# One max-estimate unit issued ahead of the scores of its step in a fused attention kernel

**Profile.** The page is one execution under the profiler, slowest core; times in us unless marked ns, Lnnn a source line. Parts: engine busy times, 40 slices in busy tenths (PEclk is TensorE's granted clock), DMA queues, the critical chain, the costliest instruction groups (busy, mean ns, idle before and its releaser), DMA issues. The chain is left out here.

```text
span 8275.6 us, 186132 instructions
## 1 busy us (share of the span) xinstructions
PE 7194.5 (87%) x73814; PEld 3174.4 (38%) x73814; DVE 5928.9 (72%) x12851; ACT 4930.4 (60%) x9814; POOL 2510.3 (30%) x2443
## 2 busy tenths in 40 slices
PE   5999999768999996777589999999998759999979
PEld 2333333343333333344334444444444523333335
DVE  3888888637999986666556666666665439998855
ACT  3777887626888883333245555555554228888852
POOL 4222222032222110333334444545444232112200
PEclk9999999988999998777779999999999659999989
DMA  3334334104433421000100000000000133344310
GB/s 84 80 93 98 87 80 97 36 17 96 96 87 79 92 63 33 12 13 12 49 10 7 8 7 8 7 8 7 6 4 18 47 69 86 77 95 96 86 29 13
DMA packets 318099, 412.61 MB, mean 50 GB/s; under 512 B 56341, under 2 KB 237861, under 8 KB 317240
## 3 DMA queue, kind: packets, MB, share of 16 engines
q1 hardware_dynamic: 315704, 400.18, 21.0%
q10 hardware_dynamic: 1536, 0.53, 0.0%
HBM read 225.41 MB, written 174.66 MB: 48 GB/s over the span
## 5 line engine op out<-in xcount | busy, mean ns | idle before, releaser
L668 ACT ACTIVATE a_probs<-scores_ps 128x512 f32<-128x512 f32 (+2 forms) x5248 | 2821.1, 591 | 356.6 <-PE scores_ps L586 263.1
L727 DVE TENSOR_REDUCE a_unit_max<-bank 128x1 f32<-128x512 f32 x3072 | 2003.9, 683 | 180.9 <-PE bank L573 145.8
L603 PE MATMUL bank<-a_probs,a_v_sb 128*9 128x256 f32 (+1 forms) x20992 | 1614.5, 379 | 29.6 <-ACT a_out_sb L675 20.4
L1267 ACT ACTIVATE cross_probs<-scores_ps 128x512 f32<-128x512 f32 (+1 forms) x1792 | 869.0, 571 | 771.2 <-PE scores_ps L1164 771.2
L1347 DVE TENSOR_REDUCE cross_unit_max<-bank 128x1 f32<-128x512 f32 x1536 | 1006.3, 687 | 319.3 <-PE bank L1150 316.1
L1434 POOL TENSOR_TENSOR cross_added<-cross_probs 128x1024 f32<-128x1024 f32 x384 | 902.3, 2350 | 942.9 <-PE bank L1197 853.6
L586 PE MATMUL scores_ps<-a_stack 64*128 64x256 bf16 (+1 forms) x10496 | 1131.1, 275 | 60.2 <-ACT a_probs L668 56.2
L727 DVE TENSOR_REDUCE a_unit_max<-scores_ps 128x1 f32<-128x512 f32 x1536 | 1049.8, 683 | 171.0 <-PE scores_ps L573 153.8
L573 PE MATMUL bank<-a_stack 63*128 63x512 bf16 (+2 forms) x3413 | 1040.3, 372 | 7.6 <-DMA a_stack<-a_stack_dram 2.0
L586 PEld LDWEIGHTS scores_ps<-a_stack 64*128 64x128 bf16 (+1 forms) x10496 | 373.4, 96 | 990.3 <-ACT a_probs L668 831.7
L796 POOL CAST a_parts<-a_qk 128x512 bf16<-128x512 f32 (+3 forms) x240 | 125.5, 523 | 1885.5 <-ACT a_qk L687 1804.7
(11 more groups left out here) (417 smaller groups left out, 10458.6 us busy)
## 6 DMA issues: line engine op xcount, KB each, us to landing
a_stack_dram<-a_parts SPq DMA_DIRECT2D x288, 400.2 KB, 4.1
a_stack<-a_stack_dram SPq DMA_DIRECT2D x256, 348.2 KB, 8.0
a_stack<-a_stack_dram SPq DMA_DIRECT2D x128, 444.2 KB, 10.0
a_ctxT<-in_ctxT SPq DMA_DIRECT2D x48, 400.2 KB, 4.8
a_stack_dram<-a_parts SPq DMA_DIRECT2D x288, 64.0 KB, 2.4
a_stack_dram<-a_parts SPq DMA_DIRECT2D x96, 128.0 KB, 2.5
f_x<-x_after_dram SPq DMA_DIRECT2D x32, 256.0 KB, 3.8
x_after_dram<-a_res SPq DMA_DIRECT2D x48, 128.0 KB, 4.4
```

The lines of the kernel that those rows point to most:

```text
L603: ins = pe.matmul(out_bank[32 * h:32 * h + V8, q0:TOK], v[0:n, e.t, 4 * e.g + h, :], A.probs[0:n, held, o + q0:o + TOK], start=(e.t == 0), ...
L668: act.activation(by_pair(A.probs[0:n, b, a * 512:(a + 1) * 512])[:, :, q0:TOK], by_pair(score_bank[(2 * e.i + a) % 3][0:n, :])[:, :, q0:TO ...
L727: ins = dve.tensor_reduce(unit_max[:, e.g % 2, qt, 2 * a + j, c:c + 1], bank[:, 0:e.s.chunks[c][1]], AX.X, ALU.max)
L1267: act.activation(probs[0:n, b, h, 0:m, :].rearrange("p m q -> p (m q)"), score_bank[h][0:n, 0:m * TOK], ACT.Exp, scale=scale).then_inc(S[" ...
```

**Old kernel.**

| | before |
|---|---|
| time, median of 3 (lowest to highest) | 8267.75 us (8264.18 to 8277.31) |
| profiled execution, its own time | 8277.31 us |
| its span | 8275.6 us |
| busy of the span: PE / DVE / ACT / POOL | 87% / 72% / 60% / 30% |
| exponentials, L668, two to a step | 5248, 2821.1 us busy, 356.6 us idle before them |
| 2100 to 2900 us (inside layer 1's attention): PE busy | 771.61 us |
| the same stretch: DVE, ACT busy | 726.31, 681.34 us |
| the same stretch: granted TensorE clock | 1.00 |

**Computes.**

```python
Q = (x @ Wq.T).reshape(B, xN, NUM_HEADS, HEAD_DIM)
KV = (z @ Wkv.T).reshape(B, zN, 2, NUM_HEADS, HEAD_DIM)
K = KV[:, :, 0]
V = KV[:, :, 1]
attn = jnp.einsum('bqhd,bkhd->bhqk', Q, K) * SCALE
attn = jax.nn.softmax(attn, axis=-1)
O = jnp.einsum('bhqk,bkhd->bqhd', attn, V).reshape(B, xN, DIM)
return O @ Wo.T
```

**Change tried.** In the plan of `segment8` the first unit of a step stands ahead of the step's scores and the second behind them; before, both stood behind. All engines follow the plan, but ScalarE has no part in units. Nothing is computed differently, and no bank or semaphore changes.

```diff
     plan = [Ev("begin")]
     for n in range(max([end - 1] * with_core + [LAG8 - 1] + list(at) + list(units_at)) + 1):
         units = units_at.get(n, [])
+        plan += units[0:1]
         if with_core and n < end:
             plan.append(Ev("scores", s=steps[n][0], g=steps[n][1], t=steps[n][2], i=cur * end + n))
-        plan += units[0:2]
+        plan += units[1:2]
         i = n - LAG8
         if with_core and LAG8 <= n < end or with_tail and n < LAG8:
             plan.append(Ev("pv", s=steps[i][0], g=steps[i][1], t=steps[i][2], i=cur * end + i, nxt=i < 0))
```

**Estimate beforehand.** It took TensorE as nearly full in the attention stages (771.61 of 800 us). 2624 steps x 0.16 us = 420 us, less some 50, gave about +370 us: 8640 us, between 8400 and 8820 us.

**Outcome.** The edit cost 0.88% of the run time.

| | before | after |
|---|---|---|
| time, median | 8269.35 us (4 runs, 8264.18 to 8277.31) | 8347.03 us (4 runs, 8323.68 to 8351.48) |
| ratio to before | | 1.0088, 95% interval 1.0066 to 1.0108 |
| first to last exponential, layer 0 | 1454.6 us | 1487.8 us |
| the same, layer 1 | 1180.7 us | 1203.5 us |
| the same, layer 3 | 1181.4 us | 1204.9 us |

The kernel became slower by 78 us, 30 ns for each of its 2624 steps, where 370 us were forecast. It lies in the three stages with the changed order: they lost 33.2, 22.8 and 23.5 us, 79.5 in sum, while all the rest of the two profiled executions differs by 9 us the other way. (The stage lengths are taken from the start times of the exponentials in the trace.)

A forecast was written before the change was run, and what follows sets the result against it.

The forecast's parts named there:

- The step of the prediction that failed: Attention steps: even and odd unit stream side by side; scores between them idle half the rows, about 0.21 us TensorE a step.
- 420 us less some 50: All 2624 steps at 0.16 us, less steps whose units already start apart because a bank came free late: about +370 us.
- The term that was mis-sized: Net TensorE loss per attention step: 0.16 us where the ScalarE loop is tight, up to 0.21 where side jobs bind.
- the forecast loss of pairing: Attention steps: units streaming singly, one ahead of the scores and one behind, add about 0.21 us of TensorE each step.
- that floor: ScalarE's least time for an attention step: two exponentials, about 1.19 us, against steps of 1.42 us.
- The idle 0.47 us ahead of the scores: Before the next scores' weight load: pv streaming, not a gap for the first unit; true room about 0.04 us.
- The way to the other side: Scores' lower half overlaps the unit, single units feed VectorE evenly; a third of ScalarE's 356.6 us idle vanishes: 8150 us; faster 0.10.

**Why the direction was right and the size wrong.**

**What the change costs.** It makes the kernel 78 us slower (8269.35 to 8347.03 us, ratio 1.0088). The main cause is a loop of two engines, TensorE and ScalarE, made longer on one side of the array. TensorE may start a step's scores only when ScalarE has finished the first exponential of the step before, and that exponential starts when the upper rows of the array have delivered their scores. The unit (the matmul of 512 keys for the maximum) that now stands ahead of the scores uses these upper rows. With only the halves of the two units exchanged, so that the unit ahead uses the lower rows, the kernel took 8261.83 us, 0.9999 of before, and the loss was gone. The same exchange in the old order changed nothing that could be measured (ratio 1.0008). TensorE's clock plays no part in layers 1 and 3, where it was granted in full in both kernels.

**How the loop reads in the trace.** In the timeline of the kernel before, in a step that nothing else holds up, the scores' weight load, the exponentials and the next scores' load:

```profile
2646.38 0.12 PEld L586 LDWEIGHTS scores_ps<-a_stack 64*128 64x128 bf16 x4 [0.17 <-issue]
...
2646.87 2.23 ACT L668 ACTIVATE a_probs<-scores_ps 128x512 f32<-128x512 f32 x4 [0.41 <-PE scores_ps L586]
...
2647.52 0.12 PEld L586 LDWEIGHTS scores_ps<-a_stack 64*128 64x128 bf16 x4 [0.47 <-ACT a_probs L668]
```

From the scores' load it is 0.49 us to the first exponential, 0.60 for it, 0.05 back: 1.14 us. And in the kernel after, with the unit just ahead at 2643.32:

```profile
2643.32 0.39 PE L574 MATMUL bank<-a_stack 63*128 63x512 bf16 x1
2643.36 0.14 PEld L587 LDWEIGHTS scores_ps<-a_stack 64*65 64x65 bf16 x3
...
2644.03 2.24 ACT L669 ACTIVATE a_probs<-scores_ps 65x512 f32<-65x512 f32 x4 [0.23 <-PE scores_ps L587]
...
2644.67 0.13 PEld L587 LDWEIGHTS scores_ps<-a_stack 64*128 64x128 bf16 x4
```

0.67 us to the exponential, in a quarter of the steps 0.70, and round in 1.31 us. 0.70 less 0.49 is 0.21 us, the 512 columns of the unit at 2.4 GHz. Before, 1% of the 2624 steps had 0.60 to 0.76 us between the scores' load and the first exponential; after, 38% did. With the halves of the units exchanged 25% did, nearly all of them at 0.60 us.

**The step of the prediction that failed.** It held that the even and the odd unit fit into a step only because they stream side by side, that with the scores between them each leaves half of the rows idle, and that a step so gains 0.16 to 0.21 us of TensorE, 420 us less some 50. Behind it stood the premise that matmuls of the two halves start in the order of the program. The trace shows the lower half going ahead of an upper half that is still streaming, and in such a step it is 0.55 us from the first weight load of scores and units to that of pv (the product with V), before and after. Over all blocks with two units the shortest tenth stands at 0.54 and 0.55 us; three quarters took up to 0.65 us before and up to 0.75 us after, so a longer block does occur, but not in every step. The Trainium skill, TensorEngine Tiling (Array Packing), Key Properties, states that tiles operate independently and load weights and multiply in parallel; for the starts the trace agrees, with an odd unit in the lower rows that began 0.10 us ahead of upper scores that stand before it in the program. The semaphore increments that tell ScalarE of the scores were not independent: in all 2624 steps the upper scores' came ahead of the lower scores', as in the program, although the lower matmul had started first in 1791 of them.

That the kernel became slower, as forecast, is therefore no proof of the forecast's reason: that a unit ahead in the upper rows makes the loop with ScalarE longer is not in it.

**The term that was mis-sized.** 0.16 us for each of 2624 steps was charged; 0.03 us was measured (78 / 2624). The lengthening of 0.21 us is real, but it falls on the loop, and only where the unit and the scores follow each other closely. Where the exponential is late anyway, the unit streams while the scores wait for it: the unit began at 2644.47 and the scores loaded at 2644.67, when the exponential was done. In such steps the forecast loss of pairing does occur; the block took 0.75 us to pv's load at 2645.22. The forecast also took two exponentials, 1.19 us, as the least that a step can last. The second one starts 0.49 us behind the first, ahead of its end, and steps of 1.14 us occur, so that floor was too high.

**What held.** The idle 0.47 us ahead of the scores was rightly read as pv streaming and not as room. In the kernel after, a unit's load right behind pv stands 0.55 us behind pv's in the median; before, the scores' load stood there at 0.58 us, and 0.59 in the step that was read. So the unit found 0.03 us where 0.04 were expected.

**The way to the other side.** The prediction's rival was that the halves overlap and units that come singly feed VectorE evenly, so that ScalarE idles less and the time drops to 8150 us. Its first half was true; the second was not: ScalarE's idle time before exponentials rose from 356.6 to 495.9 us.

**What VectorE had to do with it.** It limits the order before, and hides part of the cost of the change. With every full reduction cut to half of its keys the old order took 8171.18 us and the new one 8310.50, 139 us apart instead of 78. In layers 1 and 3 the new order did not gain from it at all (1203.2 against 1203.5 us in layer 1), the old one gained 27 us and more in each (1180.7 to 1153.4 us in layer 1).

**What stays open.** With reductions halved, the unit in the lower rows brought back 87 of the 139 us. The other 52 have two candidates that no run parts. One is that the first exponential still comes late: the increment for the upper scores waits for a lower matmul that stands before it in the program, and with it the exponential started 0.60 instead of 0.49 us behind the load in a quarter of the steps. An estimate from these figures is 0.11 us x 0.25 x 2624, some 70 us at most. The other is the pairing lost while scores wait. Why this late exponential costs nothing in sum with full reductions (8261.83 us) is open too; there layer 0 took 11 us more than before and layers 1 and 3 took 5 us less each. With both units ahead of the scores the kernel took 8297.47 us (ratio 1.0038), less than with one ahead; layers 1 and 3 were even faster than before, and layer 0 slower. So keeping the pair gave back 50 of the 78 us, and the loop alone does not explain that, while with the halves exchanged, and no pair, nothing was lost. How the 78 us divide between the loop and the pair is not known.

**What to carry to other kernels.**

Before work is put ahead of a matmul that another engine waits for, ask on which rows of the array it runs, and which half of the result closes the loop; here a unit in that half made the waiting engine 0.21 us late, and in the other half 0.11 us. For the load of the array count the columns of each row half, and do not add them in program order. For the moment at which another engine hears of a result, count what stands ahead of it in the program in the other half as well. A wait's named releaser is to be tested by making it faster: here the wait grew, and the engine named was not the cause.

**What the runs showed of the hardware.**

Matmuls in different row halves do not start in the order of the program: the lower half's scores started 0.01 us behind a unit in the upper half while the upper half's own scores started 0.23 us behind it. Their semaphore increments did come in the order of the program: in all 2624 steps the upper half's ahead of the lower half's, and an upper one came 0.40 us after the start of its matmul, instead of 0.28, where an earlier lower matmul had started late. A weight load that stands first behind pv started 0.55 us behind pv's first load in the median, for a unit as for a side job (a projection or transpose), in line with pv's streaming. ScalarE's exponentials of 128x512 ran 0.60 us each, but the second started 0.49 us behind the first, so a row's mean overstates what a pair of them costs.
